# High parts of the second layer's first weights: made on GpSimd in place of ScalarE

## What was changed

`act_w1_high` is no longer called for parts 0 to 5 in ScalarE's steps of the first layer. GpSimd gets a function that does the same, `w1_high`, and calls it for parts 0 to 5 between its powers. Parts 6 and 7 stay on ScalarE.

```diff
+            def w1_high(i):
+                if BATCHES_READ[i]:
+                    pool.wait_ge(scores_done, BATCHES_READ[i] * KV * PAIRSTEPS)
+                pool.wait_ge((w1_even_loaded, w1_odd_loaded)[i % 2], (i // 2 + 1) * 16 * KT)
+                first = PART_ORDER[i] * 2 * W_PART
+                nc.gpsimd.tensor_scalar(w1[:, first:first + W_PART], w1_raw[i % 2], W_SCALE, None,
+                                        ALU.mult).then_inc(w1_hi_ready, 1)
+
+            w1_high(0)
             ln_power(pool, front_norm(0), FRONT)
+            w1_high(1)
             for f in range(1, BATCH):
                 ln_power(pool, front_norm(f), FRONT)
                 ln_power(pool, tail_norm(f - 1))
+                if f < BATCH - 1:
+                    w1_high(2 * f)
+                    w1_high(2 * f + 1)
             ln_power(pool, tail_norm(BATCH - 1))
 ...
                     if b and (k, s) == (1, 1):
                         act_xt_b16(b - 1)
-                    if (k, s) == (2, 3):
-                        act_w1_high(max(2 * b - 2, 0) if b != 1 else 1)
-                    if b >= 2 and (k, s) == (3, 1):
-                        act_w1_high(2 * b - 1)
```

## What the kernel has to compute

```python
x = L0_attn_x
x = _layernorm(x + _L0_attn_ref(x, ...))     # 16 heads of 16, softmax over 512 tokens
x = _layernorm(x + _L0_ffn_ref(x, ...))      # bf16/fp8 gate, gelu, up, down; 1024 hidden
x = _layernorm(x + _L1_attn_ref(x, L1_attn_Wq, L1_attn_Wk, L1_attn_Wv, L1_attn_Wg, L1_attn_Ws, ...))
x = _layernorm(x + _L1_ffn_ref(x, ...))

def _L1_attn_ref(hidden_states, Wq, Wk, Wv, Wg, Ws, Wo, g_norm_weight):
    q = to_heads(hidden_states @ Wq, DK)
    k = to_heads(hidden_states @ Wk, DK)
    v = to_heads(hidden_states @ Wv, DV)
    s = jnp.clip(to_heads(hidden_states @ Ws, M), CLAMP_MIN, CLAMP_MAX)
    g = (hidden_states @ Wg).reshape(b, t, H, DV)
    ...
```

## Where the time went without the edit

| | |
|---|---|
| time, median of 3 runs | 1213.25 us (1213.21 to 1213.35) |
| the profiled execution: time | 1213.84 us |
| the profiled execution: span | 1212.0 us |
| TensorE (PE) busy over the span | 1100.0 us, 91% |
| VectorE (DVE) | 857.4 us, 71% |
| ScalarE (ACT) | 618.3 us, 51% |
| GpSimd (POOL) | 88.2 us, 7% |
| 120 to 270 us of the span (merged batches): PE, DVE, ACT, POOL busy | 134.7, 101.8, 121.7, 5.3 us |

### Profiler output for the unedited kernel

The page is one execution under the profiler, slowest core; times in us unless marked ns, Lnnn a source line. Parts: engine busy times, 40 slices in busy tenths (PEclk is TensorE's granted clock), DMA queues, the critical chain, the costliest instruction groups (busy, mean ns, idle before and its releaser), DMA issues.

```text
span 1212.0 us, 23825 instructions
## 1 busy us (share of the span) xinstructions
PE 1100.0 (91%) x8776; PEld 697.1 (58%) x8776; DVE 857.4 (71%) x1703; ACT 618.3 (51%) x1859; POOL 88.2 (7%) x61
## 2 busy tenths in 40 slices
PE   5757989886579999999999999999999999999997
PEld 3422333333237667776767776767776667666664
DVE  3776467776748888748888748888658888576444
ACT  3776787873345555425555435555335555333331
POOL 1100000000031010101010101010101010100000
PEclk8888999996789999999999999999999999999999
DMA  2501000110020000000000000000002000000000
GB/s 66 201 36 65 1 31 14 65 62 0 2 86 1 1 0 0 19 1 1 1 0 0 19 1 1 1 0 9 9 1 76 0 0 35 1 18 1 35 35 36
DMA packets 7407, 28.21 MB, mean 23 GB/s; under 512 B 1585, under 2 KB 2097, under 8 KB 6449
## 3 DMA queue, kind: packets, MB, share of 16 engines
q1 hardware_dynamic: 7344, 27.35, 6.2%
HBM read 21.05 MB, written 2.10 MB: 19 GB/s over the span
## 4 chain that ended last, share of the span: by engine, by line
issue 77%; DVE 9%; PE 9%; ACT 2%; DMA 2%; POOL 1%; POOLq 0%; DVEq 0%; ACTq 0%; SPq 0%
PE ps L1284 2%; PE ps L1341 2%; PE ps L1308 1%; PE ps L1274 1%; DVE region_b_sb L793 1%; PE ps L1324 1%; ACT region_b_sb L436 1%; DMA region_b_sb<-in_w_ff 1%; DMA region_b_sb<-in_w_out 1%; DVE region_a_sb L818 1%; DVE region_b_sb L811 1%; DVE x_sb L256 1%; DVE bn_sb L240 1%; DVE region_b_sb L813 1%; PE ps L1292 1%
## 5 line engine op out<-in xcount | busy, mean ns | idle before, releaser
L1459 PE MATMUL ps<-region_a_sb 128*128 (+1 forms) x768 | 185.9, 379 | 2.1 <-ACT region_b_sb L513 2.1
L1444 PE MATMUL ps<-region_a_sb 128*128 128x512 f16 x576 | 132.0, 382 | 10.8 <-ACT region_b_sb L504 6.8
L436 ACT ACTIVATE region_b_sb<-ps 128x1024 f32<-128x1024 f32 x128 | 123.2, 1026 | 29.0 <-PE ps L1274 29.0
L519 ACT ACTIVATE region_b_sb<-ps 128x256 f32<-128x256 f32 x128 | 51.9, 406 | 126.7 <-PE ps L1459 126.7
L1459 PEld LDWEIGHTS ps<-region_a_sb 128*128 128x128 f16 x768 | 72.3, 98 | 72.1 <-issue 4.8
L951 DVE RECIPROCAL region_b_sb<-region_b_sb 128x512 f32<-128x512 f32 x32 | 107.3, 3353 | 1.1
L1444 PEld LDWEIGHTS ps<-region_a_sb 128*128 (+1 forms) x576 | 56.0, 98 | 72.5 <-ACT region_b_sb L504 7.1
L377 POOL TENSOR_TENSOR region_b_sb<-region_b_sb,half_sb 128x8 f32<-128x8 f32 x32 | 52.4, 1636 | 578.3 <-DVE region_b_sb L956 578.3
L544 ACT ACTIVATE region_a_sb<-ps 128x128 f32<-128x128 f32 x256 | 66.9, 284 | 43.1 <-PE ps L1573 43.1
L555 ACT ACTIVATE region_b_sb<-ps,region_b_sb 128x64 f32<-128x64 f32 x256 | 77.9, 336 | 15.7 <-DVE region_b_sb L1033 14.5
L1622 PE MATMUL ps<-w_out_sb,region_b_sb 128*128 128x256 f16 x768 | 85.8, 273 | 0.0
(11 more groups left out here) (175 smaller groups left out, 2034.3 us busy)
## 6 DMA issues: line engine op xcount, KB each, us to landing
w_out_sb<-in_w_all SPq DMA_DIRECT2D x16, 448.0 KB, 4.2
xs_sb<-x_sb SPq DMA_DIRECT2D x8, 512.0 KB, 3.4
region_b_sb<-in_w_ff SPq DMA_DIRECT2D x3, 1024.0 KB, 4.9
region_b_sb<-in_x_t SPq DMA_DIRECT2D x4, 512.0 KB, 3.5
x_sb<-in_x SPq DMA_DIRECT2D x1, 2048.0 KB, 7.8
region_b_sb<-in_w_out SPq DMA_DIRECT2D x1, 2048.0 KB, 9.5
region_a_sb<-in_w_ug SPq DMA_DIRECT2D x1, 2048.0 KB, 8.4
out_x<-x_sb SPq DMA_DIRECT2D x4, 512.0 KB, 2.6
```

The lines of the kernel that those rows point to most:

```text
L436: nc.scalar.activation(probs[:, s % 4], ps[:, 2 * (s % 2):2 * (s % 2) + 2, :], ACT.Exp).then_inc(exp_done, 1)
L1444: last = nc.tensor.matmul(ps[:, bank, :], columns_of(w, k, p, n * 128, 128), xp[:, k, :], start=(i == 0), stop=(i == len(products) - 1))
L1459: last = nc.tensor.matmul(ps[:, c % 2, :], xp[:, k, c * TOK:(c + 1) * TOK], columns_of(w, k, p, QKS, VG), start=(i == 0), stop=(i == len(p ...
```

## Forecast, written ahead of the run

It took ScalarE's pass to delay batch 1's exponential, and VectorE's chain, with TensorE waiting, to set batches 2 and 3. Terms: -1.0 + 2 x 1.0 = +1.0 us, so 1214.2 us, range 1211.9 to 1217.0.

## Timing with the edit

New time over old: 1.0197, so slower.

The changed kernel takes 1237.36 us (median, 1236.09 to 1237.98) beside 1213.24 us of the kernel before: a ratio of 1.0197, 95% interval 1.018 to 1.0215, so 24.1 us slower. The profiled execution took 1237.62 us, its span is 1235.8 us.

A forecast was written before the change was run, and what follows sets the result against it.

The forecast's parts named there:

- ScalarE's relief: Batch 1: the exponential no longer waits for ScalarE's pass to end, about 1.0 us to gain.
- A pass over 1792 columns should take about 1.6 us.: GpSimd's new high-part pass: about 1.6 us, from 3.68 us over 4096 columns, no longer than ScalarE's 1.70 us.
- If GpSimd and VectorE slow one another: 0.5 us more: Batches 2 and 3, part 2's high part: both engines running together delay the low part by 0.5 us more.
- The slower case: GpSimd stands still while VectorE normalises: 1.5 us lost twice, about 1216 us; slower by over 0.2% had chance 0.29.
- The low part starts 0.4 to 0.5 us later.: Batches 2 and 3: GpSimd starts part 2's high part only after the tail's power, delaying the low part 0.4 to 0.5 us.
- the prediction's sum: Whole kernel: 1.0 us gained in batch 1, 1.0 us lost in each of batches 2 and 3, +1.0 us.
- The first of the two places in batches 2 and 3: The first of each batch's two passes: hidden behind TensorE's work, which runs on without a gap.
- the second place: Batches 2 and 3: VectorE's normalise, low part and gate rounding, which TensorE waits for; about 1.0 us lost in each.
- ScalarE's freed time: Batches 2 and 3: the freed 1.7 us can't repay the loss; the faster case had 1 to 2 us in each of three batches.

## Review

### Why the prediction was wrong

The prediction said 1214.2 us, within 0.2% of before; the kernel took 1237.36 us, 24 us more than before.

**The main cause.** While a GpSimd pass runs, VectorE's normalise does not. One of its instructions took 4.82 us in place of 0.41 us beside one pass of 4.73 us; the four took 10.18 us in place of 1.38 us beside two. That is 4.4 + 8.8 + 8.8 = 22.0 us on the path over three batches. The three batches grew by 25.9 us in the profiled execution. What goes beyond the hold came with TensorE's lower clock behind the gaps (batch 2 grew by 10.3 us for a hold of 8.8 us), less what ScalarE's relief gave back. The start was 1.8 us shorter. With five such passes added to the kernel before, whose results nobody read, the time rose by 2.26% with the same holds, where the change itself cost 1.97%. Nothing but the passes' running beside VectorE is needed for the loss.

The Trainium skill's page "SBUF — State Buffer", section "Who interferes with whom", says that GpSimd and VectorE share one pair of SBUF ports, and that whichever of the two has the pair blocks the other fully for its whole instruction, and that `tensor_scalar` and `cast` from SBUF to SBUF can be among those of VectorE that take it. The traces agree for both beside a pass of 1792 columns (10.18 against 1.38 us, and, with the pass put behind the normalise, a cast of 5.10 against 0.69 us). Beside slow pieces of 448 columns they do not: pieces of 1.33 to 1.44 us added only 0.25 us, and the measurement decides. Two instructions of VectorE that read PSUM beside the changed kernel's first pass took 1.22 and 0.41 us, as before (1.23 and 0.41 us).

**"A pass over 1792 columns should take about 1.6 us."** This step failed first: 4.73 us. It was scaled from a pass over 4096 columns of 3.68 us, which has two operations. The new pass has one, and measured side by side over the same columns one operation took 4.73 us and two took 1.69 us, with a float16 or a float32 result alike. With a second operation (times 1.0) in the changed kernel the ratio fell from 1.0197 to 1.0087: some 13 us of the 24 were this form, the longer holds that it brings included. The Trainium skill's "GPSIMD Engine Reference", section "Engine selection", calls one-input work on GpSimd roughly line-rate. That fits the two-operation form (0.94 ns a column) and not the one-operation form (2.64 ns a column); the measurement decides.

**"If GpSimd and VectorE slow one another: 0.5 us more" in each of two batches.** The mechanism was named, and its size was off by far: 8.8 us in batches 2 and 3 each, 4.4 us in batch 1, where the prediction counted none. It allowed 0.5 us without working it out from anything, where one engine stood still for nearly the length of the other's instruction, and did so once for each of two passes. The slower case that it named, GpSimd standing still while VectorE normalises, had the sides reversed: the pass started 0.06 us ahead of the normalise, and VectorE stood. Cutting each pass of the changed kernel into four instructions took the normalise from 10.18 to 2.08 us and the ratio to 1.0098.

**"The low part starts 0.4 to 0.5 us later."** With both repairs, two operations and four pieces, it started 1.0 us later and took 2.37 us in place of 2.02, so what TensorE waits for came 1.3 us later in batches 2 and 3 each, where the prediction had 1.0 us. The ratio was 1.004 (1.0024 to 1.0056): 4.0 us on the kernel before, where the prediction's sum had 1.0 us. In the profiled execution of that kernel 2.5 us of batch 2's loss is an output projection of 6.27 us in place of 3.72, at a lower clock of TensorE, and batch 1 had the reverse, 3.72 us in place of 5.41. That a gap costs TensorE its clock was no term of the sum: in the changed kernel, behind 9.36 us of idle time, it was granted 0.58 for 8.1 us, and a product of 1.04 us took 1.89 us.

**Two sums of the prediction that do not close.** A pass of 1.6 us from 206.16 us ends at 207.8 us, 0.3 us behind the low part's start at 207.50 us, not 0.4 to 0.5 us. And GpSimd standing still, at 1.5 us lost twice and 1.0 us gained, comes to 1215.2 us, not 1216 us. Neither bears on the outcome.

**What held.** ScalarE's relief in batch 1 (forecast 1.0 us): with both repairs the exponentials were 1.0 us late ahead of ScalarE's old pass and 0.05 us late behind it, so it gave 0.9 us. The normalise's hold of 1.0 us in batch 1, which the prediction left out, took that away again. The stretch of batch 1 came out 1.6 us shorter in that execution, and that was the projection's clock and not the relief. The first of the two places in batches 2 and 3 is hidden behind TensorE's work: in batch 2 that stretch is 28.12 us before and 28.15 us after. At the second place the chain runs over VectorE, and so every microsecond that it was held came out in the time. ScalarE's freed time gained nothing there: in batch 2 of the changed kernel its next exponential started 0.9 us behind the tail's power in place of 2.1 us, and the gate's rounding came 8.8 us late all the same.

**What is open.** The start up to the first power was 1.8 us shorter after the change, in one execution of each. In the kernel before the first output projection ran at a lower clock there (5.95 us) and after at full clock (3.72 us); with two operations it was 5.98 us again. The kernel with the passes behind the normalise has the same program up to there as the changed one, and was 2.5 us longer than before, so a difference of this size comes without any change. Why TensorE's clock fell at some output projections and not at others was not settled either.

### What to carry to other kernels

Ahead of moving work to GpSimd, look at what VectorE does in those microseconds: where its instructions go from SBUF to SBUF on the critical path, count the whole length of the GpSimd instruction as theirs, once for each pass. Take GpSimd's rate only from a row of the very same form, operations counted, and cut long passes that must run beside VectorE into short ones. A gap on TensorE can cost more than its length, since the products behind it may run at a lower clock (here 1.89 us for a product of 1.04 us).

### What the runs showed of the hardware that was not expected

- GpSimd's `tensor_scalar` with one operation takes 2.8 times as long as with two: 4.73 against 1.69 us for 1792 columns.
- VectorE was not held through a slow GpSimd instruction over few columns. Beside pieces of 448 columns in the slow form, of 1.33 to 1.44 us each, its instruction took 0.65 us, 0.25 us more than alone. Beside such pieces in the fast form, of 0.56 to 0.60 us, it took 0.64 to 0.65 us, the same 0.25 us more. Beside a pass of 1792 columns it was held for 4.4 of 4.7 us, and beside two in the fast form for 2.7 of 3.4 us. So "held to the end of the other's instruction" is shown for passes of 1792 columns alone. Why was not settled.
- GpSimd loses time as well where VectorE comes first. Beside the low part (2.37 us, two inputs in SBUF) a piece of 448 columns took 2.32 us in place of 0.56 in the fast form, and 2.33 us in place of 1.33 in the slow one.
- A VectorE product with two inputs in SBUF (1280 columns) beside GpSimd's first pass took 3.21 us in place of 1.49 us, held for part of the pass only. First before, then in the changed kernel:

```profile
60.51 1.49 DVE L699 TENSOR_TENSOR region_b_sb<-region_b_sb 128x1280 f32<-128x1280 f32 x1
...
58.98 4.74 POOL L369 TENSOR_SCALAR region_a_sb<-w_out_sb 128x1792 f16<-128x1792 f32 x1
...
60.10 0.41 DVE L701 TENSOR_TENSOR region_b_sb<-ps,region_b_sb 128x256 f32<-128x256 f32 x1
60.55 3.21 DVE L708 TENSOR_TENSOR region_b_sb<-region_b_sb 128x1280 f32<-128x1280 f32 x1
```
